# A three-layer product network on eight cores: two spreads of VectorE's next pair ahead of the current pair's layer-2 multiplications, x0's bf16 parts laid out d by row, another order of pairs

## The chip, the cores and the metric

The kernel runs on the 8 cores of one Trainium2 chip. Each core computes 128 of the 1024 samples, with the same weights and tables; the cores exchange nothing. The metric is device time in microseconds of the slowest core, and a time is the median of several executions. In the text PE is TensorE, DVE is VectorE, ACT is ScalarE, POOL is GpSimd.

## The reference

```python
e = jnp.stack([tbl_f[ids[:, f]] for f in range(24)], axis=1)       # (1024, 24, 16)
def _cin_forward(X0, Ws):                                         # three layers of 64
    Xk = X0
    for W in Ws:
        Wr = W.reshape(24, H_prev, 64)
        Xk = jnp.einsum('bfd,bhd,fho->bod', X0, Xk, Wr)
        outs.append(Xk.sum(axis=2))
    return jnp.concatenate(outs, axis=1)
h = jnp.concatenate([z, dense_ctx], axis=1)                       # (1024, 208)
h = jnp.maximum(h @ W_top1 + b_top1, 0.0)                         # 512
h = jnp.maximum(h @ W_top2 + b_top2, 0.0)                         # 256
y = h @ W_top3
```

## The kernel before

**Start.** POOL gathers 24 table rows per sample (L268), four features (a quad) at a time for the consumers. `split` on DVE (L583 to L589) writes each quad as three bf16 parts into `embedded_parts`; ACT permutes the same quad into `embedded_df` for a trip through memory that comes back as `grouped_x0`. PE meanwhile runs 28 multiplications without use (`keep_warm`, L329). `transpose_parts` (L339) then makes 16 multiplications, one for each d: the weights are the 96 rows (3 quad pairs x 32 rows) of `embedded_parts` at this d, the moving operand is one to three copies of the identity. DVE and ACT copy the four banks to `x0_parts`, whose columns are (d, sample).

**Layer 1** (L351, L361, L370) works on the halves of the batch, c = 0 and 1, each of two chunks u of 512 columns, and gives x1, which ACT writes twice, for the two halves of the partitions, as `x1_twice`.

**Layer 2.** Six tile pairs q for each c. A pair is first spread: `spread_for_dve(c, q, u)` or `spread_for_pool(n)` copies two rows of features each over 64 partitions by two multiplications of 32 rows (L380). A spread for DVE goes to one of two slots of `spread_ps`, a spread for POOL to `x1_ps`, from where ACT copies it to SBUF. Then DVE (L612, pairs 0 to 3) or POOL (L291, pairs 4 and 5) multiplies it by x1, and `layer2(c, q, a)` on PE (L415) sums the products of both u into `x2_ps`; each call is two multiplications with float32 weights, which the trace records as four. So a pair has two calls, a = 0 and 1, and the first waits for both units of the pair:

```python
pe.wait_ge(products_made, DVE_UNITS.index((c, q, 1)) + 1)     # layer2
if n >= 2:
    pe.wait_ge(products_made, n - 1)                          # spread_for_dve: the slot is free
pe.wait_ge(spread_copied, n)                                  # spread_for_pool
pool.wait_ge(spread_copied, n + 1)                            # product on POOL
```

PE's order is written out by hand, call by call. The order of DVE's and POOL's units follows from `PAIR_ORDER`, `DVE_UNITS` and `POOL_UNITS`; `RING` = 8 buffers hold DVE's products, `POOL_RING` = 4 POOL's.

**Layer 3 and the end.** x2 is transposed by groups (L424), multiplied with a block-diagonal x0 (`interact`, L437 and L438), and summed with W2 (`sum_z3`, L449), for c = 0 between layer-2 calls of c = 1. What follows the last layer-2 call is the same for c = 1 and then three dense layers (L553 to L568).

Of the kernel before, what the change touches and what calls it, by code (L numbers as in the profile page):

```python
# [27 lines left out]
BF16 = mybir.dt.bfloat16  # L28
# [18 lines left out]
PARTS = 3  # L47
PAIR_ROWS = 32
# [20 lines left out]
PAIR_ORDER = ((0, 1, 2, 3, 4, 5), (0, 4, 1, 2, 5, 3))  # L69
# [18 lines left out]
def dlrm_cin_tower(nc, ids, tables, w0, w0_mirror, w1, w2, top1, top1_bias, top2, top2_bias, top3,  # L88
                   dense_t, identity, select_g, select_f, select_h, sum_h, same_sample, out):
    with ExitStack() as ctx:  # L90
        def sb(name, shape, dtype=F32):
            return ctx.enter_context(nc.sbuf_tensor(name, shape, dtype))
# [13 lines left out]
        embedded_parts = sb("embedded_parts", [P, QUAD_PAIRS, PAIR_ROWS, DIM], BF16)  # L106
# [218 lines left out]
        def _(pe):  # L325
# [6 lines left out]
            def transpose_parts():  # L332
# [3 lines left out]
                for d in range(DIM):  # L336
# [3 lines left out]
                                          embedded_parts[:, :, :, d].rearrange("p j r -> p (j r)"),  # L340
# [145 lines left out]
            pe.wait_ge(w1_loaded, 16 * 2 * NJ)  # L486
            layer2(0, 0, 0)
            spread_for_dve(0, 1, 0)
            layer2(0, 0, 1)
            spread_for_dve(0, 1, 1)  # L490
            spread_for_pool(0)
            layer2(0, 1, 0)
            spread_for_dve(0, 2, 0)
            spread_for_pool(1)
            layer2(0, 1, 1)
            spread_for_dve(0, 2, 1)
            spread_for_pool(2)
            layer2(0, 2, 0)
            spread_for_dve(0, 3, 0)
            spread_for_pool(3)  # L500
            layer2(0, 2, 1)
            spread_for_dve(0, 3, 1)
            spread_for_pool(4)
            layer2(0, 3, 0)
            spread_for_dve(1, 0, 0)
            spread_for_pool(5)
            layer2(0, 3, 1)
            spread_for_dve(1, 0, 1)
            spread_for_pool(6)
            layer2(0, 4, 0)  # L510
            spread_for_dve(1, 1, 0)
            spread_for_pool(7)
            layer2(0, 4, 1)
            spread_for_dve(1, 1, 1)
            layer2(0, 5, 0)
            layer2(0, 5, 1)
            layer2(1, 0, 0)
            spread_for_dve(1, 2, 0)
# [54 lines left out]
        def _(dve):  # L573
            def split(i):
# [4 lines left out]
                parts = [embedded_parts[:, i // 2, first + QUAD * t:first + QUAD * (t + 1), :] for t in range(PARTS)]  # L579
# [36 lines left out]
            nc.vector.memset(embedded_parts[:, :, 2 * PART_ROWS:, :], 0.0).then_inc(pads_cleared, 1)  # L616
# [227 lines left out]
```

## Time and profile before

| what | us |
|---|---|
| median of 3 executions | 106.16 |
| the three | 104.87, 106.16, 106.55 |
| the profiled execution, as timed | 106.11 |
| its span, slowest core | 104.3 |
| time around the span | 1.8 |
| spans of the eight cores | 102.3 to 104.3 |

The span goes from the first to the last instruction of a core; 106.11 is the same execution as the runs are timed. An engine's busy time is a sum over the whole span, and the waits in one stage say nothing of another. Matmul ends are modelled, so the spacing of starts is the better measure on PE.

### The profile page before, as it was taken

The page shows a single profiled execution, that of the slowest core. Times are in us where ns is not written, and L with a number is a line of the kernel's source. Part 1 is how long each engine was busy: PE and PEld are TensorE (multiplying, and loading weights), DVE is VectorE, ACT ScalarE, POOL GpSimd, SP SyncE. Part 2 cuts the span into 40 slices and gives each one's busy share as a digit, 9 for nine tenths or more (in the row PEclk, how much of TensorE's full clock was granted, in tenths as well). Part 3 has the DMA queues.
Part 4 walks back from the last instruction along what each step waited for, and adds up shares of the span by engine and source line. Part 5 has one row for each costly group of instructions (what it writes and reads, how often), then busy time and mean ns, then how long its engine had stood idle before and what let it go on. Part 6 is the DMA issues. An engine that isn't in the chain of part 4 may idle for free.

```text
span 104.3 us, 1083 instructions; the slowest of 8 cores (102.3 to 104.3 us)
## 1 busy us (share of the span) xinstructions
PE 67.7 (65%) x398; PEld 28.5 (27%) x399; DVE 38.6 (37%) x71; ACT 31.2 (30%) x59; POOL 53.6 (51%) x47
## 2 busy tenths in 40 slices
PE   0000000000699699999959595699997999977992
PEld 0000000000244484222201111112223446616980
DVE  0028313303030344676754554847745062011021
ACT  4000101101010147566771333735232220044031
POOL 0878777777776002700000189999999993000000
PEclk9999999999999999999985999999999999999999
DMA  1799960000000242000000000000000000000000
GB/s 26 182 238 234 251 126 7 6 6 6 6 8 8 76 47 28 0 6 3 0 0 0 0 0 0 0 0 0 0 0 0 6 0 0 3 3 0 6 0 0
DMA packets 5704, 3.35 MB, mean 32 GB/s; under 512 B 3425, under 2 KB 5234, under 8 KB 5698
## 3 DMA queue, kind: packets, MB, share of 16 engines
q1 hardware_dynamic: 4928, 3.08, 12.3%
q0 software_dynamic: 768, 0.20, 2.6%
q8 instruction: 3, 0.05, 0.2%
q14 instruction: 3, 0.02, 0.1%
q10 hardware_dynamic: 2, 0.00, 0.0%
HBM read 3.08 MB, written 0.20 MB: 31 GB/s over the span
## 4 chain that ended last, share of the span: by engine, by line
POOL 37%; PE 32%; issue 20%; DMA 4%; ACT 4%; DVE 1%; POOLq 0%; DVEq 0%
POOL embedded L268 22%; POOL pool_products L291 11%; PE x_ps L415 9%; PE spread_ps L339 3%; PE x_ps L370 3%; PE x_ps L449 3%; PE x_ps L351 2%; PE spread_ps L361 2%; POOL z_tree L307 2%; DMA embedded<-in_tbl,ids_sb 2%; POOL block_x L281 2%; DMA ids_sb<-in_ids 2%; PE x_ps L329 1%; ACT squares L666 1%; ACT x_twice L666 1%
## 5 line engine op out<-in xcount | busy, mean ns | idle before, releaser
L268 POOL DMA_INDIRECT embedded<-in_tbl,ids_sb x24 | 23.4, 975 | 9.2 <-issue 7.0
L329 PE MATMUL x_ps<-select_tile,ident_bf 128*128 128x512 bf16 x34 | 9.5, 432 | 27.0 <-DMA embedded<-in_tbl,ids_sb 27.0
L291 POOL TENSOR_TENSOR pool_products<-pool_spread,x_twice 128x1024 f32<-128x1024 f32 x8 | 18.7, 2356 | 16.1 <-ACT pool_spread L666 16.1
L612 DVE TENSOR_TENSOR products<-spread_ps,x_twice 128x1024 f32<-128x1024 f32 x16 | 19.5, 1224 | 16.0 <-PE spread_ps L380 16.0
L415 PE MATMUL x_ps<-products,w_sb 128*64 128x512 f32 x64 | 18.2, 653 | 4.4 <-DVE products L612 4.4
L329 PEld LDWEIGHTS x_ps<-select_tile,ident_bf 128*128 128x128 bf16 x35 | 3.7, 110 | 31.8 <-issue 28.9
L666 ACT ACTIVATE pool_spread<-x_ps 128x1024 f32<-128x1024 f32 x8 | 8.2, 1024 | 10.4 <-PE x_ps L380 10.4
L281 POOL TENSOR_TENSOR block_x<-grouped_x,mask 128x1536 f32<-128x1536 f32 x2 | 5.7, 2840 | 7.6 <-DMA grouped_x<-x_groups 7.6
L666 ACT ACTIVATE embedded_df<-embedded 128x64 f32<-128x64 f32 x6 | 2.2, 360 | 24.2 <-DMA embedded<-in_tbl,ids_sb 24.2
L603 DVE TENSOR_TENSOR squares<-squares,spread_ps 112x1024 f32<-112x1024 f32 (+2 forms) x6 | 7.3, 1220 | 4.5 <-PE spread_ps L361 3.1
L415 PE MATMUL x_ps<-pool_products,w_sb 128*64 128x512 f32 x32 | 8.1, 606 | 0.7 <-POOL pool_products L291 0.7
L583 DVE CAST embedded_parts<-embedded 128x64 bf16<-128x64 f32 x6 | 1.2, 201 | 19.4 <-DMA embedded<-in_tbl,ids_sb 19.4
L666 ACT ACTIVATE squares<-x_ps 112x512 f32<-112x512 f32 (+2 forms) x12 | 6.5, 593 | 4.3 <-PE x_ps L351 4.3
L415 PEld LDWEIGHTS x_ps<-products,w_sb 128*64 128x64 f32 x64 | 4.3, 140 | 10.4 <-issue 5.0
L370 PE MATMUL x_ps<-squares,w_sb 112*64 112x512 f32 (+2 forms) x24 | 6.5, 618 | 0.0
L380 PE MATMUL spread_ps<-x_parts,select_tile 32*128 32x512 bf16 x32 | 6.4, 398 | 0.0
L666 ACT ACTIVATE x_twice<-x_ps 64x512 f32<-64x512 f32 x8 | 4.7, 591 | 1.3 <-PE x_ps L370 1.1
L380 PEld LDWEIGHTS spread_ps<-x_parts,select_tile 32*128 32x128 bf16 x32 | 1.5, 91 | 13.2 <-issue 10.7
L380 PE MATMUL x_ps<-x_parts,select_tile 32*128 32x512 bf16 x16 | 4.1, 379 | 0.0
L666 ACT ACTIVATE z<-x_ps 64x32 f32<-64x32 f32 (+2 forms) x5 | 1.0, 200 | 10.2 <-PE x_ps L449 5.6
L666 ACT ACTIVATE x<-x_ps 128x256 f32<-128x256 f32 x4 | 2.1, 613 | 5.5 <-PE x_ps L415 5.5
L351 PE MATMUL x_ps<-x_parts,select_left 96*128 96x512 bf16 x12 | 3.6, 380 | 0.0
(73 smaller groups left out, 73.0 us busy)
## 6 DMA issues: line engine op xcount, KB each, us to landing
top_sb<-in_top SPq DMA_DIRECT2D x1, 512.0 KB, 5.0
w_sb<-in_w SPq DMA_DIRECT2D x5, 96.0 KB, 4.0
select_f_sb<-in_select_f SPq DMA_DIRECT2D x1, 448.0 KB, 4.2
embedded<-in_tbl,ids_sb POOLq DMA_INDIRECT x24, 2.4
w_sb<-in_w SPq DMA_DIRECT2D x1, 384.0 KB, 4.3
top_z<-in_top SPq DMA_DIRECT2D x1, 256.0 KB, 4.7
select_g_sb<-in_select_g SPq DMA_DIRECT2D x1, 192.0 KB, 5.0
x_groups<-embedded_df SPq DMA_DIRECT2D x1, 192.0 KB, 1.9
```

The costliest lines, as they stand in the source:

```text
L268: nc.gpsimd.indirect_dma_start(out=embedded[:, f, :], out_offset=None, in_=tables[f], in_offset=bass.IndirectOffsetOnAxis(ap=ids_sb[:, f:f ...
L281: nc.gpsimd.tensor_tensor(block_x0[:, g, 1:, :], grouped_x0[:, g, :].unsqueeze(3).broadcast_to(shape), mask[:].unsqueeze(1).unsqueeze(1).b ...
L291: nc.gpsimd.tensor_tensor(pool_products[:, n % POOL_RING], pool_spread[:, n], x1_twice[:, c, u].unsqueeze(1).broadcast_to([P, 2, BANK]), A ...
L329: nc.tensor.matmul(x1_ps[:, 0], ident_bf16[:, 0], select_tile[:].rearrange("p f h -> p (f h)")[:, 0:BANK], start=True, stop=True)
L339: mm = nc.tensor.matmul(parts_banks[0:X0_ROWS, bank, n * P:(n + copies) * P], embedded_parts[:, :, :, d].rearrange("p j r -> p (j r)"), id ...
L351: nc.tensor.matmul(left_banks[n % 2], select_left[0:X0_ROWS, g, :], x0_parts[0:X0_ROWS, k * BANK:(k + 1) * BANK], start=True, stop=True).t ...
L370: mm = nc.tensor.matmul(x1_ps[u * HIDDEN:(u + 1) * HIDDEN, c, :], w0_sb[0:rows, g, :], squares[0:rows, g, (2 * c + u) * BANK:(2 * c + u + ...
L380: mm = nc.tensor.matmul(to[:, a, :], select_tile[rows, 2 * t:2 * t + 2, :].rearrange("p f h -> p (f h)"), x0_parts[rows, k * BANK:(k + 1) ...
L415: mm = nc.tensor.matmul(x2_ps[u * HIDDEN:(u + 1) * HIDDEN, c, :], w1_sb[:, t % 2, t // 2, :], of_q[:, a, :], start=(q == order[0] and a == ...
L603: nc.vector.tensor_tensor(at, at, spread_ps[rows, n % 2].rearrange("p u n -> p (u n)"), ALU.mult).then_inc(squares_made, 1)
L612: nc.vector.tensor_tensor(products[:, n % RING], slot_of(c, q, u), x1_twice[:, c, u].unsqueeze(1).broadcast_to([P, 2, BANK]), ALU.mult).th ...
L666: return nc.scalar.activation(dst, src, ACT.Copy)
```

## The change

Three edits. The two spreads of DVE's next pair now both stand ahead of the first `layer2` call of the current pair on PE; before, one stood behind each call. `embedded_parts` has its dimensions in another order, so that the 96 rows of one d lie side by side, and DVE's writes of 16 neighbouring elements become writes with a step of 96 elements. In the second half, the order of the pairs is 0, 1, 2, 4, 3, 5 and no longer 0, 4, 1, 2, 5, 3, and interactions and `sum_z3(0)` stand elsewhere between them. No work is added or removed; waits stay as the helpers set them.

```diff
-PAIR_ORDER = ((0, 1, 2, 3, 4, 5), (0, 4, 1, 2, 5, 3))
+PAIR_ORDER = ((0, 1, 2, 3, 4, 5), (0, 1, 2, 4, 3, 5))
-        embedded_parts = sb("embedded_parts", [P, QUAD_PAIRS, PAIR_ROWS, DIM], BF16)
+        embedded_parts = sb("embedded_parts", [P, DIM, QUAD_PAIRS, PAIR_ROWS], BF16)
-                                          embedded_parts[:, :, :, d].rearrange("p j r -> p (j r)"),
+                                          embedded_parts[:, d].rearrange("p j r -> p (j r)"),
             pe.wait_ge(w1_loaded, 16 * 2 * NJ)
+            spread_for_dve(0, 1, 0)
             layer2(0, 0, 0)
-            spread_for_dve(0, 1, 0)
+            spread_for_dve(0, 1, 1)
             layer2(0, 0, 1)
-            spread_for_dve(0, 1, 1)
             spread_for_pool(0)
+            spread_for_dve(0, 2, 0)
+            spread_for_dve(0, 2, 1)
             layer2(0, 1, 0)
-            spread_for_dve(0, 2, 0)
             spread_for_pool(1)
             layer2(0, 1, 1)
-            spread_for_dve(0, 2, 1)
             spread_for_pool(2)
...
-            layer2(1, 4, 0)
-            layer2(1, 4, 1)
+            spread_for_dve(1, 3, 0)
+            layer2(1, 1, 0)
+            layer2(1, 1, 1)
+            spread_for_dve(1, 3, 1)
             pe.wait_ge(block_ready, 2)
             pe.wait_ge(top_loaded, 16 * len(TOP_LOADS))
             interact(0, range(CHUNK_G))
-            layer2(1, 1, 0)
-            spread_for_dve(1, 3, 0)
-            interact(1, range(CHUNK_G))
-            layer2(1, 1, 1)
-            spread_for_dve(1, 3, 1)
             layer2(1, 2, 0)
             layer2(1, 2, 1)
+            interact(1, range(CHUNK_G))
+            layer2(1, 4, 0)
+            layer2(1, 4, 1)
             sum_z3(0)
+            layer2(1, 3, 0)
+            layer2(1, 3, 1)
             layer2(1, 5, 0)
             layer2(1, 5, 1)
-            layer2(1, 3, 0)
-            layer2(1, 3, 1)
...
-                parts = [embedded_parts[:, i // 2, first + QUAD * t:first + QUAD * (t + 1), :] for t in range(PARTS)]
+                parts = [embedded_parts[:, :, i // 2, first + QUAD * t:first + QUAD * (t + 1)].rearrange("p d f -> p f d")
+                         for t in range(PARTS)]
```

On PE, from the first DVE spreads of layer 2 on. `spread_ps` is written for DVE, `x1_ps` by L380 for POOL; L370 is layer 1, L415 a `layer2` call. Before:

```order
L380 MATMUL spread_ps<-x0_parts,select_tile 128x512 x4
L370 MATMUL x1_ps<-squares,w0_sb 64x512 x2
L415 MATMUL x2_ps<-products,w1_sb 64x512 x2
L380 MATMUL spread_ps<-x0_parts,select_tile 128x512 x2
L415 MATMUL x2_ps<-products,w1_sb 64x512 x2
L380 MATMUL spread_ps<-x0_parts,select_tile 128x512 x2
L380 MATMUL x1_ps<-x0_parts,select_tile 128x512 x2
L415 MATMUL x2_ps<-products,w1_sb 64x512 x2
L380 MATMUL spread_ps<-x0_parts,select_tile 128x512 x2
L380 MATMUL x1_ps<-x0_parts,select_tile 128x512 x2
L415 MATMUL x2_ps<-products,w1_sb 64x512 x2
```

The same place on PE after the change:

```order
L380 MATMUL spread_ps<-x0_parts,select_tile 128x512 x4
L370 MATMUL x1_ps<-squares,w0_sb 64x512 x2
L380 MATMUL spread_ps<-x0_parts,select_tile 128x512 x2
L415 MATMUL x2_ps<-products,w1_sb 64x512 x2
L380 MATMUL spread_ps<-x0_parts,select_tile 128x512 x2
L415 MATMUL x2_ps<-products,w1_sb 64x512 x2
L380 MATMUL x1_ps<-x0_parts,select_tile 128x512 x2
L380 MATMUL spread_ps<-x0_parts,select_tile 128x512 x4
L415 MATMUL x2_ps<-products,w1_sb 64x512 x2
L380 MATMUL x1_ps<-x0_parts,select_tile 128x512 x2
L415 MATMUL x2_ps<-products,w1_sb 64x512 x2
```

A pair's two DVE spreads (x4) now stand in one piece ahead of the calls of the pair before it; POOL's spreads stand alone behind the calls.

On PE, in the second half, between the transposes of x2 for c = 0 and `sum_z3(0)` (L449), where only POOL's pairs read `pool_products`. Before, from the transposes on:

```order
L424 MATMUL x1_ps<-ident,x2 128x128 x4
L380 MATMUL spread_ps<-x0_parts,select_tile 128x512 x2
L415 MATMUL x2_ps<-pool_products,w1_sb 64x512 x4
L437 MATMUL x1_ps<-block_x0,grouped_x2 64x104
L438 MATMUL x1_ps<-block_x0,grouped_x2 64x96
```

After the change, from the transposes on:

```order
L424 MATMUL x1_ps<-ident,x2 128x128 x4
L380 MATMUL spread_ps<-x0_parts,select_tile 128x512 x2
L415 MATMUL x2_ps<-products,w1_sb 64x512 x4
L380 MATMUL spread_ps<-x0_parts,select_tile 128x512 x2
L437 MATMUL x1_ps<-block_x0,grouped_x2 64x104
L438 MATMUL x1_ps<-block_x0,grouped_x2 64x96
```

A pair of DVE's takes the place of POOL's pair 4, which now comes after both interactions.

On DVE, in `split`, the four instructions of one quad. After the change the three that write `embedded_parts` have two free dimensions, where one of 64 elements sufficed before:

```order
L584 CAST embedded_parts<-embedded 128x4x16
L586 TENSOR_TENSOR embedded_rest<-embedded,embedded_parts 128x64
L588 CAST embedded_parts<-embedded_rest 128x4x16
L590 TENSOR_TENSOR embedded_parts<-embedded_rest,embedded_parts 128x4x16
L584 CAST embedded_parts<-embedded 128x4x16
```

Their number and order are those of before.

## Rows read from the trace of the kernel before

**Rows 1.** Span and mean granted TensorE clock of single cores.

```profile
core 1: 102.8 us, clock 1.000
...
core 5: 104.3 us, clock 0.984
...
core 7: 102.9 us, clock 1.000
```

**Rows 2.** The page: busy time of the engines, and the granted clock in slices.

```profile
PE 67.7 (65%) x398; PEld 28.5 (27%) x399; DVE 38.6 (37%) x71; ACT 31.2 (30%) x59; POOL 53.6 (51%) x47
...
PEclk9999999999999999999985999999999999999999
```

**Rows 3.** Timeline of PE on core 1: start, us, instruction [idle before <-releaser].

```profile
51.68 1.08 PE L370 MATMUL x_ps<-squares,w_sb 96*64 96x512 f32 x4
53.85 1.08 PE L415 MATMUL x_ps<-products,w_sb 128*64 128x512 f32 x4 [1.10 <-DVE products L612]
54.86 0.39 PE L380 MATMUL spread_ps<-x_parts,select_tile 32*128 32x512 bf16 x2
55.18 1.08 PE L415 MATMUL x_ps<-products,w_sb 128*64 128x512 f32 x4
...
56.20 0.59 PE L380 MATMUL x_ps<-x_parts,select_tile 32*128 32x512 bf16 x2
57.90 1.08 PE L415 MATMUL x_ps<-products,w_sb 128*64 128x512 f32 x4 [1.10 <-DVE products L612]
...
58.91 0.39 PE L380 MATMUL spread_ps<-x_parts,select_tile 32*128 32x512 bf16 x2
...
59.45 1.08 PE L415 MATMUL x_ps<-products,w_sb 128*64 128x512 f32 x4
...
62.17 1.08 PE L415 MATMUL x_ps<-products,w_sb 128*64 128x512 f32 x4 [1.11 <-DVE products L612]
...
78.08 1.94 PE L415 MATMUL x_ps<-pool_products,w_sb 128*64 128x512 f32 x8 [0.65 <-POOL pool_products L291]
...
85.65 1.39 PE L449 MATMUL x_ps<-inter,w_sb 128*64 128x64 f32 x21
```

**Rows 4.** Timeline of DVE on core 1, the first layer-2 products.

```profile
51.35 2.36 DVE L612 TENSOR_TENSOR products<-spread_ps,x_twice 128x1024 f32<-128x1024 f32 x2
55.30 2.55 DVE L612 TENSOR_TENSOR products<-spread_ps,x_twice 128x1024 f32<-128x1024 f32 x2 [1.59 <-PE spread_ps L380]
```

**Rows 5.** Timeline of POOL on core 1, its products.

```profile
57.95 2.36 POOL L291 TENSOR_TENSOR pool_products<-pool_spread,x_twice 128x1024 f32<-128x1024 f32 x1 [14.61 <-ACT pool_spread L666]
...
73.35 9.32 POOL L291 TENSOR_TENSOR pool_products<-pool_spread,x_twice 128x1024 f32<-128x1024 f32 x4
```

**Rows 6.** Timeline of ACT on core 1: first copy of a POOL spread, first copy of x2.

```profile
56.84 1.02 ACT L666 ACTIVATE pool_spread<-x_ps 128x1024 f32<-128x1024 f32 x1 [1.60 <-PE x_ps L380]
...
90.68 1.03 ACT L666 ACTIVATE x<-x_ps 128x256 f32<-128x256 f32 x2 [3.22 <-PE x_ps L415]
```

**Rows 7.** A stretch of core 5: its us, busy of PE, PEld, DVE, ACT, POOL, granted clock, DMA.

```profile
53.50:57.50 4.00, 3.70 (x10) 0.62 (x10) 1.37 (x2) 1.64 (x3) 0.00 (x0) 0.57 0.00 0
```

**Rows 8.** Instructions of L339 on core 3: duration ns min/median/max, first and last start.

```profile
L339 PEld LDWEIGHTS spread_ps<-ident_bf,embedded_parts x16: 252/276/278, 35.1 to 37.8; 128*96 128x96 bf16 x16
```

**Rows 9.** Groups by line and shape: busy us, mean ns | idle before them.

```profile
L351 PEld LDWEIGHTS x_ps<-x_parts,select_left 96*128 96x128 bf16 x12 | 1.1, 97 | 2.6 <-ACT x_parts L666 1.0 <-ACT squares L666 0.7
...
L666 ACT ACTIVATE embedded_df<-embedded 128x64 f32<-128x64 f32 x6 | 2.2, 360 | 23.3 <-DMA embedded<-in_tbl,ids_sb 19.2 <-issue 4.1
...
L583 DVE CAST embedded_parts<-embedded 128x64 bf16<-128x64 f32 x6 | 1.2, 201 | 18.5 <-DMA embedded<-in_tbl,ids_sb 15.6 <-issue 2.9
...
L666 ACT ACTIVATE z<-x_ps 64x64 f32<-64x64 f32 x2 | 0.4, 218 | 5.6 <-PE x_ps L449 5.6
```

**Rows 10.** Timeline of PE on core 3 around the transposes of the parts.

```profile
35.12 3.06 PE L339 MATMUL spread_ps<-ident_bf,embedded_parts 128*96 128x384 bf16 x16 [0.50 <-DVE embedded_parts L589]
38.02 0.81 PE L329 MATMUL x_ps<-select_tile,ident_bf 128*128 128x512 bf16 x3
```

More of the change, by code:

```diff
@@ L486, in _ @@
             pe.wait_ge(w1_loaded, 16 * 2 * NJ)
+            spread_for_dve(0, 1, 0)
             layer2(0, 0, 0)
-            spread_for_dve(0, 1, 0)
+            spread_for_dve(0, 1, 1)
             layer2(0, 0, 1)
-            spread_for_dve(0, 1, 1)
             spread_for_pool(0)
+            spread_for_dve(0, 2, 0)
+            spread_for_dve(0, 2, 1)
             layer2(0, 1, 0)
-            spread_for_dve(0, 2, 0)
             spread_for_pool(1)
             layer2(0, 1, 1)
-            spread_for_dve(0, 2, 1)
             spread_for_pool(2)
+            spread_for_dve(0, 3, 0)
+            spread_for_dve(0, 3, 1)
             layer2(0, 2, 0)
-            spread_for_dve(0, 3, 0)
             spread_for_pool(3)
             layer2(0, 2, 1)
-            spread_for_dve(0, 3, 1)
             spread_for_pool(4)
+            spread_for_dve(1, 0, 0)
+            spread_for_dve(1, 0, 1)
             layer2(0, 3, 0)
-            spread_for_dve(1, 0, 0)
             spread_for_pool(5)
             layer2(0, 3, 1)
-            spread_for_dve(1, 0, 1)
             spread_for_pool(6)
@@ L511, in _ @@
             spread_for_dve(1, 1, 0)
+            spread_for_dve(1, 1, 1)
+            layer2(0, 4, 1)
             spread_for_pool(7)
-            layer2(0, 4, 1)
-            spread_for_dve(1, 1, 1)
             layer2(0, 5, 0)
             layer2(0, 5, 1)
+            spread_for_dve(1, 2, 0)
+            spread_for_dve(1, 2, 1)
             layer2(1, 0, 0)
-            spread_for_dve(1, 2, 0)
             layer2(1, 0, 1)
@@ L522, in _ @@
             transpose_groups(0, 1)
-            spread_for_dve(1, 2, 1)
-            layer2(1, 4, 0)
-            layer2(1, 4, 1)
+            spread_for_dve(1, 3, 0)
+            layer2(1, 1, 0)
+            layer2(1, 1, 1)
+            spread_for_dve(1, 3, 1)
             pe.wait_ge(block_ready, 2)
@@ L614, in product @@
                                         ).then_inc(products_made, 1)
-            nc.vector.memset(embedded_parts[:, :, 2 * PART_ROWS:, :], 0.0).then_inc(pads_cleared, 1)
+            nc.vector.memset(embedded_parts[:, :, :, 2 * PART_ROWS:], 0.0).then_inc(pads_cleared, 1)
             dve.wait_ge(select_loaded, 48)
```

## The prediction

> **What bounds the kernel now.** I read the cores view first. Core 5 has a span of 104.3 us at a mean clock of 0.984, core 1 has 102.8 and core 7 102.9 at 1.000 [rows 1]. The page of core 5 shows where: one gap in the granted clock, in slices 20 and 21 [rows 2], and a look at that stretch alone gives 0.57 for the 4.0 us from 53.5 [rows 7], that is, mostly the lower level (1.2 GHz) in place of the upper (2.4 GHz). Cores 0 and 5 have this gap, the other six don't, and they agree otherwise, so it costs 104.3 - 102.8 = 1.5 us. The times fit: 102.9 (the slowest core without the gap) plus the 1.8 around the span is 104.7, close to the lowest run (104.87); the profiled 106.11 and the median 106.16 are runs with a gap on some core. So I work on core 1, at full clock, and treat the gap apart.
>
> PE is the busiest engine (65%) [rows 2], but the share hides two stages. From 53.85 to 78.08 PE waits for the products of DVE once per pair, and the first of the two calls takes the wait: idle 1.10 at 53.85 and at 57.90, 1.11 at 62.17 [rows 3], and 1.11 once more for the next pair. At 78.08 it waits 0.65 for POOL's pair 4 of the second half. From there to 90.68, when ACT may copy x2 [rows 6], PE has no wait. So the waits after 53.85 are 1.10 + 1.11 + 1.11 + 0.65 = 3.97 us, and this is what a better order can take.
>
> The cause of the three waits is in the same rows. The first call starts at 53.85, the spread behind it at 54.86, the second call at 55.18; the spread of the second unit stands behind that. DVE starts its product at 55.30, 0.44 after the spread, and makes two in 2.55 us [rows 4]; PE can't go on before both are made. Spread, product and call stand in one ring.
>
> **The spreads moved ahead.** Prices by the spacing of starts [rows 3]: a call followed by a spread 54.86 - 53.85 = 1.01; two calls in a row 0.86 each (8 records of 1.94 less the tail of the last); a lone spread 55.18 - 54.86 = 0.32; a DVE and a POOL spread together 59.45 - 58.91 = 0.54, since they partly use other rows of the array. Two DVE spreads of one pair use the same rows, so 2 x 0.32 at most; three spreads in a row I take at 0.54 + 0.32 = 0.86.
>
> The new order, on core 1. Spread (0,1,0) goes into the idle stretch between layer 1 (51.68 + 1.01 = 52.69) and 53.85, where it costs nothing; the first calls still wait for products 0 and 1, which end at 51.35 + 2.36 = 53.71 [rows 4]. DVE makes product 2 from 53.75. Spread (0,1,1) is at 54.86 as before, so product 3 ends at 55.30 + 1.22 = 56.52, one product earlier. Second call 55.18, POOL's spread 0 at 56.19 (before: 56.20), spreads (0,2,0) and (0,2,1) behind it, the second of which needs product 3 at 56.52 and so starts near 56.73; call (0,1,0) at 57.05 and not 57.90. From here a pair costs PE two calls with something behind them (2.02), one lone POOL spread (0.32) and three spreads together (0.86) = 3.20. One wait is new: POOL's next spread needs ACT's copy of the last one, which begins 56.84 - 56.20 = 0.64 after the spread or a little less and takes 1.02 [rows 6]. The two POOL spreads of one pair are 1.33 apart and the copy needs about 1.5, so 0.2 more, three times. A pair then takes 3.4, against 62.17 - 57.90 = 4.27. DVE needs 2 x 1.25 = 2.5 of that, so it is no longer awaited: its products for pair q + 1 are made while PE multiplies pair q. The call of (0,3,0) comes at 57.05 + 2 x 3.37 = 63.8, where before it was 62.17 + 4.27 = 66.4.
>
> The wait that a spread adds in front of the calls is for product (q,1), which the call behind it awaits anyway: nothing is blocked that could have run. POOL's first spread comes at the same time, so POOL starts at 57.8 (before 57.95 [rows 5]), is held no more by the second spread, and has its two last products of the first half by 67.2. PE needs them at about 66.6 for pair 4 (whose second product is ready at 62.5) and at 69.6 for pair 5: no wait.
>
> **The order of the second half.** PE is at the transposes of c = 0 at 74.0. Pairs 0, 1 and 2, with the interactions, fill the time until POOL's pair 4 is called at 80.3. POOL's second set runs from about 72.8 in four equal parts of 9.32 / 4 = 2.33 [rows 5], so pair 4 is ready at 77.5 and pair 5 at 82.2; pair 5 is called last, at about 85.2. The wait of 0.65 goes, with 2.7 us to spare. Calls are the same 24; 15 instead of 16 are followed by something else than a call (0.15 less), but the spreads are less often paired with POOL's (6.42 instead of 6.24, 0.18 more). Sum: 3.97 - 0.6 for ACT's copy + 0.15 - 0.18 = 3.3; walking through the calls one by one, as above, puts the end of the last at 87.0 instead of 90.65, 3.7, the difference being in how the groups of spreads pack. I take **3.6**, nearer to the walk, which follows each wait. If POOL bound the end, calls (1,5) would wait from 85.2; this cover of 3 us is the reason for pricing the new order at nothing.
>
> **The parts d by row.** The 16 multiplications of L339 take 38.02 - 35.12 = 2.90 us, 0.18 each [rows 10], whether they stream 384 columns or 128. Their weight loads take 276 ns for 96 columns at a step of 32 bytes [rows 8]; a load of 128 neighbouring bf16 columns takes 97 [rows 9]. So the loads set the pace. With neighbouring columns the streams do: per bank 384, 384, 256 and 128 columns; at 512 columns in 0.214 (half of two records of a call, 0.86 / 4) that is 0.16 + 0.16 + 0.11 + about 0.09 for the last, where a load is the longer (21 pairs of load and short matmul in 1.39 at 64 columns, 0.066 each [rows 3]) = 0.52, times 4 = 2.1. **0.8 saved**, between 0 (a load of 96 stays slow) and 0.95.
>
> The Trainium skill (TensorE: Matmul & The Clock Gate, Weight-path perf modes) says that the fast load is on when there are 128 weights, so with 96 it would be off before and after. By its figure for plain loads, columns / 1.2 ns, an estimate is 80 ns, and the sum is the same.
>
> Against it, DVE's writes of 16 neighbours become writes with a step of 192 bytes. Nothing on DVE does this in the trace. From below: a cast of 64 elements takes 201 ns [rows 9], 67 ns of it for the elements at about the rate of its large operations (1.22 us for 1024 elements), and may stay so: 0. From above: on ACT 64 elements cost 360 ns written with a step and 218 without [rows 9], 0.14 more, for three writes 0.43. Only the last quad's four instructions count; the five before lie beside the gathers. I take 0.2, between the ends as DVE's fixed part is smaller. On core 3 PE stood idle for 0.50 until the last part [rows 10], so it is paid there; on core 1, where the useless multiplications end later than the parts, it is hidden. Net 0.8 - 0.2 = **0.6** on the slowest core.
>
> The Trainium skill (Vector Engine (DVE) Microarchitecture Reference, The SBUF access granule) says that an output stepping by 24 words every element took about 2.5 ns per element instead of 1.05. By that the estimate is 64 x 1.45 = 93 ns an instruction, 0.28 for the three writes, and the net would be 0.5; no run here shows it yet.
>
> **The sum.** 3.6 + 0.6 = 4.2 on a core at full clock: 102.9 - 4.2 + 1.8 = **100.5**. Against the profiled 106.11 this is 5.6 less, of which 1.5 is the gap in the clock; against the median, 106.16, it is 5.3%.
>
> **Rivals.** (a) The gap in the clock stays. On cores 0 and 5 it began after the idle 1.10 ahead of 53.85, but six cores had the same idle time and no gap. After the change this stretch is broken by one spread, and the later ones go; but the first calls still wait for the same product. A gap of 3.4 us at half clock costs 1.7 if PE is busy all through, and PE now has no slack to hide it: 100.5 + 1.6 = 102.1. Two of the three runs before had it. (b) One of the two parts doesn't come: either loads stay slow or the writes eat them (0.6 lost), or PE is held by ACT's copies and the product ring at 3.9 per pair (0.5 x 4 = 2.0 lost): 101.1 to 103.1, with a centre at 102.5. (c) Slower: the PE stream of 53 to 87 falls to the lower clock for long. The spreads use 32 of 128 rows of the array, they now stand in groups of three, and 12 us of this stretch at half clock would cost 6 and bring 106.5; all of it 116. It decides from about 11 us on. Against it: the stretch of the same spreads and calls after 57.5 was granted the upper clock throughout, with idle time in it [rows 1, 2]. (d) The order doesn't reach PE's stream: excluded, since the program order shows the pairs of spreads in one piece ahead of the calls.
>
> **How the numbers follow.** Forecast without gap 0.50, (a) 0.30, (b) 0.14, (c) 0.03, better than 99.5 0.03. The range takes the forecast's bounds (4.2 + 0.3 for the stepped writes at no price and 0.5 for the waits on ACT: 99.3) and reaches over (a) to 102.8. What a measurement can tell from no change is 2%, 104.0 to 108.3. Below 104.0 are all cases but (c) and the upper edge of (b): faster 0.92, same 0.05, slower 0.03.
>
> **What would show it.** L339 spacing near 0.13 and its load near 100 ns; the last quad's writes on DVE 201 to 340 ns; calls of successive pairs 3.4 apart with no wait of PE for DVE after 53; waits of PE on ACT's copies of 0.2; no wait for POOL at pairs 4 and 5; ACT's copy of x2 for c = 1 at 86.5 on cores at full clock. It is wrong if the lower clock shows up in the denser stream, if PE's groups of three spreads take much over 0.86, or if POOL comes to be awaited.

## The result and the profile after

The changed kernel takes 100.34 us (median of 4, 100.31 to 100.45), the kernel before 106.25 beside it: ratio 0.9484, 95% interval 0.9411 to 0.9556. The forecast was 100.5. The cores view of the profiled execution (100.45 us) has no core with a gap in the clock; single cores, span and mean granted clock:

```profile
core 1: 98.5 us, clock 1.000
...
core 5: 98.6 us, clock 1.000
...
core 7: 97.8 us, clock 1.000
```

Set against [rows 1], the 106.11 fell by 5.7: 1.4 is the gap that cores 0 and 5 had (104.3 against 102.9), 4.3 is the difference of the slowest cores at full clock (102.9 to 98.6). The page of the slowest core, busy time:

```profile
PE 65.9 (67%) x399; PEld 27.7 (28%) x399; DVE 41.5 (42%) x71; ACT 31.2 (32%) x59; POOL 53.8 (55%) x47
```

The instructions are those of before [rows 2]; the time came out of waits. Timeline of PE on core 1, first half of layer 2, the answer to [rows 3]:

```profile
52.75 0.39 PE L380 MATMUL spread_ps<-x_parts,select_tile 32*128 32x512 bf16 x2
53.79 1.08 PE L415 MATMUL x_ps<-products,w_sb 128*64 128x512 f32 x4 [0.65 <-DVE products L613]
...
56.13 0.81 PE L380 MATMUL spread_ps<-x_parts,select_tile 32*128 32x512 bf16 x4
56.88 1.08 PE L415 MATMUL x_ps<-products,w_sb 128*64 128x512 f32 x4
...
58.21 1.08 PE L415 MATMUL x_ps<-products,w_sb 128*64 128x512 f32 x4
59.40 0.39 PE L380 MATMUL x_ps<-x_parts,select_tile 32*128 32x512 bf16 x2
59.41 0.81 PE L380 MATMUL spread_ps<-x_parts,select_tile 32*128 32x512 bf16 x4
60.15 1.08 PE L415 MATMUL x_ps<-products,w_sb 128*64 128x512 f32 x4
...
63.42 1.08 PE L415 MATMUL x_ps<-products,w_sb 128*64 128x512 f32 x4
...
67.27 0.60 PE L380 MATMUL spread_ps<-x_parts,select_tile 32*128 32x512 bf16 x4
67.80 1.08 PE L415 MATMUL x_ps<-pool_products,w_sb 128*64 128x512 f32 x4
```

Read the first calls of successive pairs: 56.88, 60.15 and 63.42, that is 3.27 a pair where it was 4.27, and no wait for DVE behind 53.79. The POOL spread at 59.40 comes 1.19 after the call at 58.21 and not 1.01: this 0.18 is the new wait for ACT's copy, three times in all. POOL and ACT on core 1, to set beside [rows 5, 6]:

```profile
57.66 9.34 POOL L291 TENSOR_TENSOR pool_products<-pool_spread,x_twice 128x1024 f32<-128x1024 f32 x4 [15.70 <-ACT pool_spread L667]
...
72.68 9.32 POOL L291 TENSOR_TENSOR pool_products<-pool_spread,x_twice 128x1024 f32<-128x1024 f32 x4
```

```profile
86.40 1.04 ACT L667 ACTIVATE x<-x_ps 128x256 f32<-128x256 f32 x2 [3.28 <-PE x_ps L415]
```

POOL is 0.67 earlier at its second set, and pair 4, called at 79.6 now, finds its products ready since 77.3 (72.68 and half of 9.32). From the first call to ACT's copy of x2 it is 86.40 - 53.79 = 32.61 us, before 90.68 - 53.85 = 36.83: 4.22 less. The stretch of core 5 from 54 to 86 us (its length, then busy us of PE, PEld, DVE, ACT and POOL, the clock, DMA) shows PE busy almost throughout:

```profile
54.00:86.00 32.00, 31.66 (x198) 11.53 (x198) 16.47 (x14) 12.64 (x20) 26.84 (x17) 1.00 0.00 1
```

Now the parts. The load of L339 on core 5, as in [rows 8], and DVE's last quad on core 6:

```profile
L339 PEld LDWEIGHTS spread_ps<-ident_bf,embedded_parts x16: 119/123/123, 36.7 to 38.5; 128*96 128x96 bf16 x16
```

```profile
35.08 0.33 DVE L584 CAST embedded_parts<-embedded 128x64 bf16<-128x64 f32 x1 [3.38 <-DMA embedded<-in_tbl,ids_sb]
35.44 0.27 DVE L586 TENSOR_TENSOR embedded_rest<-embedded,embedded_parts 128x64 f32<-128x64 f32 x1
35.74 0.33 DVE L588 CAST embedded_parts<-embedded_rest 128x64 bf16<-128x64 f32 x1
36.10 0.48 DVE L590 TENSOR_TENSOR embedded_parts<-embedded_rest,embedded_parts 128x64 bf16<-128x64 f32 x1
```

The load fell from 276 to 123 ns; the four DVE instructions take 1.50 us from first start to last end. PE on core 6 and on core 1 around the transposes:

```profile
36.72 2.13 PE L339 MATMUL spread_ps<-ident_bf,embedded_parts 128*96 128x384 bf16 x16 [1.57 <-DVE embedded_parts L590]
38.69 0.81 PE L329 MATMUL x_ps<-select_tile,ident_bf 128*128 128x512 bf16 x3
39.46 0.59 PE L351 MATMUL x_ps<-x_parts,select_left 96*128 96x512 bf16 x2
```

```profile
35.48 2.08 PE L339 MATMUL spread_ps<-ident_bf,embedded_parts 128*96 128x384 bf16 x15 [1.40 <-DVE embedded_parts L590]
37.84 0.22 PE L339 MATMUL spread_ps<-ident_bf,embedded_parts 128*96 128x128 bf16 x1 [0.28 <-issue]
...
39.28 0.59 PE L351 MATMUL x_ps<-x_parts,select_left 96*128 96x512 bf16 x2 [0.58 <-DVE x_parts L595]
```

On core 6 the 16 take 38.69 - 36.72 = 1.97 us (2.90 in [rows 10]). On core 1 PE starts 1.2 us earlier and layer 1 (L351) begins only 0.2 earlier: ACT and DVE get the first banks only at 38.06 and 38.12, 2.6 us behind the first of the 16, where on core 6 it is 0.7 (37.42 for ACT):

```profile
38.06 1.08 ACT L667 ACTIVATE x_parts<-spread_ps 96x512 bf16<-96x512 f32 x2 [3.87 <-PE spread_ps L339]
```

This late release was in no step of mine.

### The profile page after: what moved, and what is told of

The parts are those of the page before. It is cut to its first block, busy times and chain, and to the rows that moved or that the text cites. A ratio compares the mean times of both kernels' runs of the same rounds, so it can differ in the third digit from the quotient of the medians.

```text
span 98.6 us, 1084 instructions; the slowest of 8 cores (97.8 to 98.6 us)
## 1 busy us (share of the span) xinstructions
PE 65.9 (67%) x399; PEld 27.7 (28%) x399; DVE 41.5 (42%) x71; ACT 31.2 (32%) x59; POOL 53.8 (55%) x47
## 4 chain that ended last, share of the span: by engine, by line
PE 53%; POOL 23%; issue 8%; DMA 5%; ACT 5%; DVE 4%; DVEq 0%; ACTq 0%
POOL embedded L268 23%; PE x_ps L415 20%; PE x_ps L370 5%; PE spread_ps L380 4%; ACT pool_spread L667 3%; PE spread_ps L361 3%; PE x_ps L449 3%; PE x_ps L380 3%; PE x_ps L351 3%; DMA ids_sb<-in_ids 3%; DMA embedded<-in_tbl,ids_sb 2%; PE spread_ps L339 2%; DVE products L613 2%; PE x_ps L329 2%; PE x_ps L437 1%
## 5 line engine op out<-in xcount | busy, mean ns | idle before, releaser
L329 PE MATMUL x_ps<-select_tile,ident_bf 128*128 128x512 bf16 x35 | 10.6, 461 | 27.6 <-DMA embedded<-in_tbl,ids_sb 27.6
L613 DVE TENSOR_TENSOR products<-spread_ps,x_twice 128x1024 f32<-128x1024 f32 x16 | 18.9, 1220 | 7.6 <-PE spread_ps L380 7.5
L415 PE MATMUL x_ps<-products,w_sb 128*64 128x512 f32 x64 | 16.5, 609 | 0.6 <-DVE products L613 0.6
L584 DVE CAST embedded_parts<-embedded 128x64 bf16<-128x64 f32 x6 | 2.0, 340 | 15.6 <-DMA embedded<-in_tbl,ids_sb 15.6
L415 PE MATMUL x_ps<-pool_products,w_sb 128*64 128x512 f32 x32 | 8.1, 602 | 0.0
L370 PE MATMUL x_ps<-squares,w_sb 112*64 112x512 f32 (+2 forms) x24 | 6.5, 618 | 0.0
L380 PE MATMUL spread_ps<-x_parts,select_tile 32*128 32x512 bf16 x32 | 6.0, 380 | 0.1
L415 PEld LDWEIGHTS x_ps<-products,w_sb 128*64 128x64 f32 x64 | 4.1, 135 | 5.6 <-issue 3.4
L619 DVE CAST ident_bf<-ident 128x384 bf16<-128x384 f32 x1 | 0.6, 553 | 7.5 <-DMA select_g_sb<-in_select_g 7.5
L351 PE MATMUL x_ps<-x_parts,select_left 96*128 96x512 bf16 x12 | 3.6, 380 | 0.0
L361 PE MATMUL spread_ps<-x_parts,select_partner 96*128 96x512 bf16 x12 | 3.6, 382 | 0.0
```

The lines of the kernel that those rows point to most:

```text
L329: nc.tensor.matmul(x1_ps[:, 0], ident_bf16[:, 0], select_tile[:].rearrange("p f h -> p (f h)")[:, 0:BANK], start=True, stop=True)
L351: nc.tensor.matmul(left_banks[n % 2], select_left[0:X0_ROWS, g, :], x0_parts[0:X0_ROWS, k * BANK:(k + 1) * BANK], start=True, stop=True).t ...
L361: mm = nc.tensor.matmul(spread_ps[:, n % 2, u, :], select_partner[0:X0_ROWS, g, :], x0_parts[0:X0_ROWS, k * BANK:(k + 1) * BANK], start=Tr ...
L370: mm = nc.tensor.matmul(x1_ps[u * HIDDEN:(u + 1) * HIDDEN, c, :], w0_sb[0:rows, g, :], squares[0:rows, g, (2 * c + u) * BANK:(2 * c + u + ...
L380: mm = nc.tensor.matmul(to[:, a, :], select_tile[rows, 2 * t:2 * t + 2, :].rearrange("p f h -> p (f h)"), x0_parts[rows, k * BANK:(k + 1) ...
L415: mm = nc.tensor.matmul(x2_ps[u * HIDDEN:(u + 1) * HIDDEN, c, :], w1_sb[:, t % 2, t // 2, :], of_q[:, a, :], start=(q == order[0] and a == ...
```

## The experiments

There are twelve kernels. Each diff shows the lines that matter, and `...` stands for the rest. The medians come from three chips; the kernel before, timed beside each, has its lowest run at 104.68 to 104.75 on all of them, so the medians can be set beside each other to 0.2 us or so. By a gap I mean a core whose mean granted clock is under 0.99; the kernel before had one on some core in 14 of 19, 10 of 17 and 9 of 11 executions on three chips and 3 of 7 later on the last.

**The layout alone.**

```diff
-        embedded_parts = sb("embedded_parts", [P, QUAD_PAIRS, PAIR_ROWS, DIM], BF16)
+        embedded_parts = sb("embedded_parts", [P, DIM, QUAD_PAIRS, PAIR_ROWS], BF16)
...
```

> The kernel before with only the new layout of the parts (d by row). Theory: weight loads of L339 fall from 276 to 123 ns and its 16 multiplications from 2.9 to 2.0 us, DVE's last four instructions of a quad grow from 0.95 to 1.5 us, net 0.4 us at layer 1's start where the useless multiplications end before the last part, 0.9 where they end later. The idle 1.1 us of PE ahead of the first layer-2 call is unchanged, so the gap in the clock should still show on some core in half or more of the executions: 105.8 with a gap, 104.3 without. Rival (the layout carries the gain of the whole change): 102 or less.

105.79 us (104.59 to 106.11), before 106.09, ratio 0.9994 (0.9932 to 1.0055). The lowest runs are 104.59 and 104.69. Six of 11 executions have a gap. The layout is worth 0.1 at the slowest core. Core by core, at full clock, six are 0.2 to 0.4 shorter than in the kernel before, and cores 5 and 7, the slowest, are not shorter: they are the late ones of this chip.

**The order alone**: the changed kernel with the lines of the layout put back.

```diff
-        embedded_parts = sb("embedded_parts", [P, DIM, QUAD_PAIRS, PAIR_ROWS], BF16)
+        embedded_parts = sb("embedded_parts", [P, QUAD_PAIRS, PAIR_ROWS, DIM], BF16)
...
```

> The changed kernel with the old layout of the parts, so the order on PE and of the pairs alone. Theory: the stretch from layer 1's start to the last layer-2 call is that of the changed kernel (4.2 us shorter than before at full clock), weight loads of L339 at 276 ns again; layer 1 starts 0.4 later relative to the last gather than with the new layout: 100.7 us, no gap in the clock. Rival (layout worth 0.6 or more): 101.0. Rival (the gap's going depends on the layout): 102.2 in some executions.

100.50 us (100.40 to 100.63), ratio 0.9493 (0.9418 to 0.9567), no gap in 4 executions of 8 cores. From the first call to ACT's copy of x2 core 1 takes 85.48 - 52.87 = 32.61 us, as in the changed kernel. So the order carries all but about 0.2 us, and the gap's going is its doing too.

**The first half's order alone**, with the pair order, the second half and the layout of before. The edit is shown against the kernel before.

```diff
+            spread_for_dve(0, 1, 0)
             layer2(0, 0, 0)
-            spread_for_dve(0, 1, 0)
+            spread_for_dve(0, 1, 1)
             layer2(0, 0, 1)
-            spread_for_dve(0, 1, 1)
             spread_for_pool(0)
+            spread_for_dve(0, 2, 0)
+            spread_for_dve(0, 2, 1)
             layer2(0, 1, 0)
-            spread_for_dve(0, 2, 0)
             spread_for_pool(1)
...
```

> The kernel before with the two DVE spreads ahead of the first call in the first half only; pair order, second half and layout as before. Theory: PE reaches the transposes of c = 0 some 2.5 us earlier, but pair 4 of the second half is called next and POOL has it ready only at about 77.5, some 0.6 earlier than before, so PE waits 2.5 to 3 us there (before: 0.65) and the whole gains 0.6 to 0.8 us at full clock: 104.0, and 105.6 if a gap in the clock stays. Rival (the spreads alone carry the gain, the second half's order is free): 101.5.

106.84 us (106.61 to 109.54), ratio 1.0079 (1.0039 to 1.0119): 0.8% slower than before. PE on core 1 and, where the same row is followed by a gap, on core 3:

```profile
76.41 1.94 PE L415 MATMUL x_ps<-pool_products,w_sb 128*64 128x512 f32 x8 [3.24 <-POOL pool_products L291]
```

```profile
77.62 3.68 PE L415 MATMUL x_ps<-pool_products,w_sb 128*64 128x512 f32 x8 [3.24 <-POOL pool_products L291]
```

The four waits of before became one of 3.24 for POOL. The wait alone fits the theory: core 1 has no gap and a span of 101.1, 0.9 under the 102.0 that core 1 of the kernel before shows on average at full clock on this chip. But on core 3 the clock falls to its lower level before the 3.24 are over, stays there behind them, and the calls take 3.68 us in place of 1.94. Stretches of core 3:

```profile
76.50:77.00 0.50, 0.00 (x0) 0.00 (x0) 0.00 (x0) 0.00 (x0) 0.50 (x1) 0.80 0.00 0
...
79.00:81.00 2.00, 2.00 (x6) 0.47 (x4) 0.00 (x0) 0.00 (x0) 2.00 (x2) 0.50 0.00 0
```

All 10 executions have gaps, 65 of their 80 cores, at mean clocks of 0.984 or 0.967 and rarely lower; I had expected 104.0 to 105.6. On core 1 the gap takes 1.6 to 1.9 us at a mean clock of 0.983 and 2.7 to 3.3 at 0.967, more than the order gives.

**The second half's order alone**: the new pair order, and calls and interactions in the new order, DVE's spreads still behind the calls, layout as before.

```diff
-PAIR_ORDER = ((0, 1, 2, 3, 4, 5), (0, 4, 1, 2, 5, 3))
+PAIR_ORDER = ((0, 1, 2, 3, 4, 5), (0, 1, 2, 4, 3, 5))
```

> The kernel before with the new order of pairs, calls and interactions in the second half only; each DVE spread still stands behind a call, layout as before. Theory: the wait of 0.65 us for POOL goes and nothing else; the three waits for DVE of 1.1 in the first half stay, and with them the gap in the clock on some core: 104.0 without a gap, 105.6 with one. With the first half alone at 0.7 us that makes 1.3 of 4.2 for the two halves apart, so the rest comes only from both together. Rival (the second half carries the gain): 102 or less.

104.56 us (103.91 to 105.74), ratio 0.9941 (0.9884 to 0.9997), a gap in 6 of 10 executions. At full clock it gains 104.68 - 103.91 = 0.8. The two halves are best compared in one stretch, from the first layer-2 call to ACT's copy of x2 on core 1, with the upper clock throughout. First half alone, then second half alone:

```profile
52.79 1.08 PE L415 MATMUL x_ps<-products,w_sb 128*64 128x512 f32 x4 [0.65 <-DVE products L612]
...
89.01 1.03 ACT L666 ACTIVATE x<-x_ps 128x256 f32<-128x256 f32 x2 [3.22 <-PE x_ps L415]
```

```profile
52.93 1.08 PE L415 MATMUL x_ps<-products,w_sb 128*64 128x512 f32 x4 [1.09 <-DVE products L612]
...
89.01 1.03 ACT L666 ACTIVATE x<-x_ps 128x256 f32<-128x256 f32 x2 [3.28 <-PE x_ps L415]
```

That is 36.22 and 36.08 us, against 36.83 before and 32.61 with both. So the halves give 0.6 and 0.75 alone and 4.2 together: the first frees PE 3 us early, and only the second has work for PE to do until POOL is ready.

**The first spread put back** behind the first call, where PE is then idle for 1.1 us at once again.

```diff
-            spread_for_dve(0, 1, 0)
             layer2(0, 0, 0)
+            spread_for_dve(0, 1, 0)
```

> The changed kernel with spread (0,1,0) back behind the first layer-2 call, where PE then idles 1.1 us again ahead of 53.8 as in the kernel before. Theory A (the unbroken idle stretch ahead of the first call lets the clock gap come on some cores): granted clock under 1.0 on some cores in half of the executions, 101.9 to 102.3 us in those, 100.7 otherwise. Theory B (the gap needs the idle stretches that follow as well): no gap, 100.6 to 100.8; one product of DVE comes 1.2 us later and costs PE 0.3 at most.

101.85 us (101.55 to 102.27), ratio 0.9633 (0.9554 to 0.9713). Neither theory had the size. Without a gap it is 101.6, 1.2 more than the changed kernel, where I had said 0.3. PE and DVE on core 1:

```profile
52.78 1.08 PE L415 MATMUL x_ps<-products,w_sb 128*64 128x512 f32 x4 [1.10 <-DVE products L613]
53.79 0.60 PE L380 MATMUL spread_ps<-x_parts,select_tile 32*128 32x512 bf16 x4
...
56.63 0.39 PE L380 MATMUL spread_ps<-x_parts,select_tile 32*128 32x512 bf16 x2 [0.69 <-DVE products L613]
56.95 1.08 PE L415 MATMUL x_ps<-products,w_sb 128*64 128x512 f32 x4
```

```profile
54.22 4.62 DVE L613 TENSOR_TENSOR products<-spread_ps,x_twice 128x1024 f32<-128x1024 f32 x4 [1.59 <-PE spread_ps L380]
```

DVE loses a whole product (1.59 idle), the second spread of the next pair waits for it, and that spread now stands ahead of the calls: from the first call to the second pair's it is 56.95 - 52.78 = 4.17 us against 56.88 - 53.79 = 3.09 in the changed kernel. A gap is there in 2 of 4 executions, on 3 of 32 cores, and makes its core 1.0 to 1.4 us longer.

The record bears out theory A more than B. In the kernel before, the clock of core 5 is down right behind the first wait, ahead of the later ones:

```profile
54.00:54.50 0.50, 0.50 (x4) 0.00 (x0) 0.00 (x0) 0.50 (x1) 0.00 (x0) 0.60 0.00 0
```

With the spread put back the gap returns though the three later waits of 1.1 are gone; one of 0.69 is left at 56.63, and no profile of this kernel caught a gap, so its place isn't shown. In the profile of the first half alone all eight cores, with the spread in the stretch (0.65 idle behind 0.39 of work), keep the upper clock from 50 to 70 us. The changed kernel, the order alone and the five versions below that keep 28 useless multiplications had a gap on one core in 2 of 38 executions, both with four d. So cutting the stretch by one spread makes the gap rare. That it takes it away is not shown, nor why six cores of the kernel before stood the same wait without one.

**Four d side by side.** The write becomes runs of 8 bytes, the load's step 8 bytes.

```diff
-        embedded_parts = sb("embedded_parts", [P, DIM, QUAD_PAIRS, PAIR_ROWS], BF16)
+        embedded_parts = sb("embedded_parts", [P, DIM // 4, QUAD_PAIRS, PAIR_ROWS, 4], BF16)
-                                          embedded_parts[:, d].rearrange("p j r -> p (j r)"),
+                                          embedded_parts[:, d // 4, :, :, d % 4].rearrange("p j r -> p (j r)"),
...
```

> The changed kernel with four d side by side in the parts: DVE writes runs of four bf16 (8 bytes), a weight load reads columns at a step of 8 bytes. Theory (DVE pays for every lone element, the load for every 16 bytes it opens): DVE's four instructions come back from 1.5 to about 1.0 us, the load costs 123 to 150 ns and the streams still set the pace of L339; layer 1 starts 0.4 us earlier after the last gather than in the changed kernel, 100.0 us. Rival (any step in the load costs the 276 ns of the step of 32 bytes): L339 back to 2.9 us, 100.9 us. Rival (layer 1's start is bound elsewhere, by a gather or a fixed stall): 100.3 us, no change.

100.42 us (100.37 to 101.82), ratio 0.9564 (0.9488 to 0.9640): no gain. Groups of the profile (busy us, mean ns):

```profile
L339 PEld LDWEIGHTS spread_ps<-ident_bf,embedded_parts 128*96 128x96 bf16 x16 | 2.2, 169 | 0.2
...
L585 DVE CAST embedded_parts<-embedded 128x64 bf16<-128x64 f32 x6 | 1.3, 212 | 17.0 <-DMA embedded<-in_tbl,ids_sb 15.0 <-issue 2.0
```

DVE's cost came as the theory had it: the cast of 212 ns is close to the 201 of [rows 9]. The load, at 169 ns, lies above the 123 to 150 said (123 with neighbours, 276 at 32 bytes), but L339 still takes only 2.1 us. Six cores have spans of 96.9 to 97.9, under the 98.6 of the changed kernel; cores 5 and 7 have 98.3 and 98.6. ACT's first copy of the parts on core 7:

```profile
38.14 0.59 ACT L668 ACTIVATE x_parts<-spread_ps 96x512 bf16<-96x512 f32 x1 [4.17 <-PE spread_ps L339]
```

The transposes there began at 35.28, so the first bank is 2 us old. The rival that layer 1's start is bound elsewhere is right: the median is that of two cores which are released at 37.9 and 38.1 us, though their parts are ready earlier.

**POOL's spreads 2, 4 and 6 last**, behind the two DVE spreads (6 also ahead of call (0,4,0), with the spreads of the next pair before it).

```diff
-            spread_for_pool(2)
             spread_for_dve(0, 3, 0)
             spread_for_dve(0, 3, 1)
+            spread_for_pool(2)
...
```

> The changed kernel with POOL's spreads 2, 4 and 6 behind the two DVE spreads and not ahead of them (6 also behind those of pair 1 of the second half, ahead of call (0,4,0)). Theory: the three waits of 0.18 us of PE on ACT's copy go, DVE gets its spreads earlier, POOL is bound by its own products and notices nothing: 0.5 us less, 99.8 us. Rival (POOL's later spreads delay its products and PE waits for pair 4 or 5): 100.3 or more.

99.92 us (99.80 to 100.00), ratio 0.9488 (0.9429 to 0.9546), no gap in 6 executions. From layer 1's start (39.22 on core 5) to ACT's copy of x2 (85.91) it is 46.69 us against 47.12 (39.44 to 86.56) in the changed kernel: 0.43 less. POOL isn't missed, and the time is as forecast, but by another way than the theory's. PE on core 5:

```profile
59.91 1.08 PE L415 MATMUL x_ps<-products,w_sb 128*64 128x512 f32 x4
61.10 0.39 PE L380 MATMUL x_ps<-x_parts,select_tile 32*128 32x512 bf16 x2
...
66.45 1.94 PE L415 MATMUL x_ps<-pool_products,w_sb 128*64 128x512 f32 x8
68.32 0.39 PE L380 MATMUL x_ps<-x_parts,select_tile 32*128 32x512 bf16 x2
```

Of the three waits of 0.18 only one is gone. The other two have moved to POOL's next spread, 1.19 behind the call at 59.91 and again at 64.37, and a pair still takes 3.27 (59.91 to 63.18). The rest comes from pair 4 of the first half. Its two calls now stand in a row and take 68.32 - 66.45 = 1.87, where in the changed kernel they stood apart and took 1.02 and 1.01 (0.16 less). The spreads ahead of them stand in one group of 0.75, where there were two of 0.31 and 0.53 (0.09 less). 0.18 + 0.16 + 0.09 is the 0.43.

**Both of these edits together.**

> Both of the two edits before (four d side by side, POOL's spreads 2, 4 and 6 last) in one kernel. Theory: they touch different stages and add up, 0.9 us under the changed kernel, 99.4 us. Rival (each is hidden by something else): 99.8 to 100.3.

99.98 us (99.92 to 101.61), ratio 0.9493 (0.9426 to 0.9560). The 99.4 of the theory is missed and the rival's 99.8 to 100.3 is right. Six cores now have 96.3 to 97.2; cores 5 and 7, released at 38.1, have 98.1 and 98.2. Against the kernel before this one, on the same chip, four d side by side shorten six cores by 0.3 to 0.6 at full clock and cores 5 and 7 by 0.1 at most, so the median doesn't move.

**What stalls at 38 us?** Two kernels, each the last one (both edits together) with one edit more, hold SyncE's transfers of x0 until the parts are copied. The first holds the read-back alone, as shown; the second holds the write ahead of it too.

```diff
             sp.wait_ge(x0_stored, 16)
+            sp.wait_ge(parts_copied[3], 1)
             sp.dma_start(grouped_x0[:], x0_groups.rearrange("(g b) d f -> (b d) g f", b=GROUP)
```

> The kernel with both edits (four d side by side, POOL's spreads last), and the read-back of x0 by groups (2048 small packets, issued at 35.9 to 36.8 us) held until DVE has copied the last of the parts; its reader on POOL, which needs the result for a multiplication that has 14 us of idle time behind it, has the slack. Theory (the late release of ACT and DVE at 38.1 us on cores 5 and 7, where PE's last transposing multiplication is late too, comes from this read-back running at that time): the stall goes, layer 1 starts by 38.6 on all cores, 99.2 us against 100.0 for the same kernel without the hold. Rival (the stall comes from the write of x0 before it, from fetching instructions, or is a fixed time after the start): cores 5 and 7 are released at 38 us as before and the time stays at 100.0.

> The same, with the write of x0 by groups (issued at 34 us) held as well, so that no transfer of x0 runs while the parts are transposed and copied. Theory (the read-back alone stalls): as with the read-back held, 99.2 us. Rival 1 (the write at 34 to 36 us stalls): only here the stall goes. Rival 2 (neither: instruction fetch or something of cores 5 and 7): both kernels at 100.0, cores 5 and 7 released at 38 us. POOL's block multiplication comes 3 us later, at 43 to 46 us, ahead of its first product at 57.

99.97 us (99.94 to 100.24) and 99.99 us (99.86 to 100.06); ratios 0.9460 (0.9402 to 0.9517) and 0.9454 (0.9397 to 0.9510). The medians of these two and of the two kernels before them, 99.92 to 99.99, can't be told apart. On this chip core 1 is a stalled one (in the second kernel core 3 as well, released at 37.90), and with both transfers held ACT there has nothing for 4.24 us:

```profile
38.26 1.08 ACT L669 ACTIVATE x_parts<-spread_ps 96x512 bf16<-96x512 f32 x2 [4.24 <-PE spread_ps L340]
```

No transfer runs from 34 to 39 us there, so the transfers aren't the cause. PE, behind its transposes on the same core, issues nothing for 1.05 us at that time:

```profile
38.07 0.81 PE L330 MATMUL x_ps<-select_tile,ident_bf 128*128 128x512 bf16 x3 [1.05 <-issue]
```

The next theory was that PE lacks its next instructions. Two kernels with both of the earlier edits and fewer useless multiplications ahead (22 and 16) move the place in PE's program.

```diff
-WARM_UP = 28
+WARM_UP = 22
```

> The kernel with both edits (four d side by side, POOL's spreads last) and 22 useless multiplications of PE ahead of the transposes in place of 28. They end by 33.3 us, before the last part at 34.4, so nothing that is used comes later. Theory (the stall at 38 us is PE lacking its next instructions: it sits at a fixed place in PE's program): six places earlier in the program now, it comes six multiplications later in the work, behind the three useless ones that follow the transposes, ACT and DVE are released on time and layer 1's start moves from 39.3 to under 39.0 on the stalled cores. Rival (the stall is a time, or belongs to the transposes themselves): ACT released at 38.1 us as before, 100.0 us. A gap in the clock may come from the idle stretch of 1 us ahead of the transposes; it would show as a granted clock under 1.0 from 34 us on.

> The same with 16 useless multiplications, which end by 32.0 us, 2.4 us before the last part. Theory (a fixed place in PE's program): the stall moves twelve multiplications on, into layer 1's first calls, and costs less or nothing there. Rival (a time, or the transposes): ACT released at 38.1 us on the same cores. The longer idle stretch makes a gap in the clock likelier: 101.5 to 102 us with one over the transposes and the first part of layer 1, 99.4 to 100.0 without.

100.28 us (99.82 to 100.69) and 100.62 us (100.52 to 100.78); ratios 0.9551 (0.9483 to 0.9620) and 0.9575 (0.9524 to 0.9626). Three of the 4 executions with 22 have a gap, and all 4 with 16. PE and ACT on core 1 with 22, in an execution without a gap:

```profile
34.74 2.27 PE L339 MATMUL spread_ps<-ident_bf,embedded_parts 128*96 128x384 bf16 x16 [0.95 <-issue]
36.85 0.81 PE L329 MATMUL x_ps<-select_tile,ident_bf 128*128 128x512 bf16 x3
39.34 0.59 PE L351 MATMUL x_ps<-x_parts,select_left 96*128 96x512 bf16 x2 [1.69 <-DVE x_parts L596]
```

```profile
38.12 1.08 ACT L668 ACTIVATE x_parts<-spread_ps 96x512 bf16<-96x512 f32 x2 [4.11 <-PE spread_ps L339]
```

PE's own stall is gone here, the transposes end at 36.85 by the records, and ACT still starts at 38.12. So it isn't PE standing still at a place in its program; that theory falls, and the rival (a time, or the transposes themselves) stands undivided. A strictly fixed time doesn't fit well: other cores show shorter delays of the same kind, with ACT released at 37.33 (core 0, both transfers held) or 37.70 (core 3, with 22). In the profile with 16, the clock fell over the transposes on six of eight cores (mean 0.983), after 2.4 us without work on core 1. Its transposes, then a stretch of it:

```profile
34.58 3.66 PE L339 MATMUL spread_ps<-ident_bf,embedded_parts 128*96 128x384 bf16 x16 [2.42 <-issue]
```

```profile
34.00:36.00 2.00, 1.42 (x6) 1.08 (x7) 0.40 (x2) 0.00 (x0) 0.00 (x0) 0.57 0.27 98
```

Core 1, the one with the late release, has 98.0 us with this gap as without; cores 2, 4 and 6, which have no late release, have 98.6 to 98.8 with it and had 97.2 to 97.6 in the profile with 22. The gap and the late release hide each other in part.

## Why the prediction was right, point by point

**The time and the mechanism.** 100.34 against 100.5. The ring of spread, product and call was the bound, the two moved spreads opened it, the second half's order gave PE work until POOL's pair 4, and nothing waits for POOL. Shown by the rows after, by the order alone and by the two halves apart. The sign that I had named, ACT's copy at 86.5, came at 86.40 on core 1, but not as summed: of the gain, 4.22 lie behind the first call and 0.06 ahead of it, where I had 3.6 and 0.6. That this sign fits is luck.

**The order: 3.6 said, 4.2 measured.** The term that was mis-sized is the price of spreads in a row, taken too high. Three take 56.88 - 56.13 = 0.75 (0.86 said), two take 67.80 - 67.27 = 0.53 (0.64 said); three groups of three and two of two make 0.55 us less than I had. The wait for ACT's copy (0.18 three times, 0.2 said) and the period of a pair (3.27 said 3.4) are near. What I called a sum and a walk, 3.3 and 3.7, both used these prices. The range has an error too: its lower bound by its own terms is 104.7 - 4.2 - 0.3 - 0.5 = 99.7 and not 99.3.

**The layout: 0.6 said, 0.4 for one core, 0.1 to 0.2 for the kernel.** The load was right in what it saves (0.93 against 0.8), though its 123 ns lie above the 80 of the estimate in the prediction. DVE's writes were not: the four instructions, the first a cast as in [rows 9], took 0.95 us from first start to last end and take 1.50 now, 0.55 more where I took 0.2; the range was 0 to 0.43, and the fourth, which both reads and writes with a step, more than doubled (0.23 to 0.48). I had counted only the writes. Nor was this cost hidden on core 1: in the profile after, PE waits for the last part on all eight cores, there for 1.40 us. By the Trainium skill (Vector Engine (DVE) Microarchitecture Reference, The SBUF access granule) 93 ns more per stepped write was estimated; the trace has 130 for the two casts, and decides. The same section has runs of two neighbouring 4-byte words at full rate, and the kernel with four d agrees: 212 ns. And of the 0.4, which the layout alone shows on six cores as 0.2 to 0.4, most is lost in the median, since two cores are released at 38.1 us anyway. The two misses, +0.6 and -0.4 to -0.5, cancel; the nearness of the total is partly luck.

**The gap in the clock** went, at odds of 0.5 against 0.3 in the forecast. With the first spread back behind the call gaps return. A core with one was 1.5 us longer before and is 1.0 to 1.4 longer with the spread put back; 1.6 had been said.

**The slower rival** named the wrong mechanism. In every profile of a kernel with three spreads in a row, all eight cores held the upper clock from 58 to 70 us. What did turn a half of this change into a loss was a wait: 3.24 us for POOL, then the lower level.

## What to carry to other kernels

When an engine in order waits for a product, put the feeding of the next product ahead of the consumption of this one, and check that the freed time has work to fill it: here the halves of the change gave 0.6 and 0.75 us alone, and 4.2 together. A wait on TensorE may cost more than itself, by the multiplications behind it at the lower clock, so one wait of 3.2 was worse here than four that sum to 4.0. A layout has a writer and a reader, and both are to be priced, reads by the writer included; runs of 8 bytes gave DVE its full rate and the weight load most of it. The median is that of the slowest core: before tuning a stage, see on all cores what releases it.

## What the runs showed that I had not expected

- A weight load of 96 bf16 columns costs 123 ns with neighbours, 169 at a step of 8 bytes, 276 at 32. The Trainium skill (SBUF — State Buffer, Door 1: The DMA port swizzle) describes lines of 16 bytes and a penalty for each new one; the trace agrees in kind.
- On one or two cores of each profile, which ones depending on the chip or the run, ACT and DVE see the first bank of transposed parts only at 37.9 to 38.3 us, and both at the same moment, within 0.06. With both transfers held it is 3.5 us behind the first transpose on core 1 (34.75 to 38.26) and 0.7 on core 5 (34.70 to 35.44). It isn't the x0 transfers and not PE standing still at a place in its program. The cause stays open; it holds some 0.8 us of what the layout with four d could give.
- Moving a wait is not removing it: with POOL's spreads behind DVE's, two of three waits for ACT's copy came back one spread later, and the gain was made elsewhere.
- One DVE product that starts late by an idle 1.6 us cost the kernel 1.2 us, four times what I took, because a spread that waits for it now heads PE's queue.
